# Turning the inverse row sums as eight rows and spreading them by on-chip transfers

**Profile.** The page is one execution under the profiler, slowest core; times in us unless marked ns, Lnnn a source line. Parts: engine busy times, 40 slices in busy tenths (PEclk is TensorE's granted clock), DMA queues, the critical chain, the costliest instruction groups (busy, mean ns, idle before and its releaser), DMA issues. The chain is left out here.

```text
span 895.7 us, 22501 instructions
## 1 busy us (share of the span) xinstructions
PE 828.4 (92%) x8495; PEld 688.8 (77%) x8495; DVE 670.5 (75%) x1871; ACT 591.1 (66%) x1798; POOL 398.2 (44%) x358
## 2 busy tenths in 40 slices
PE   8899999999999999999999999999999988599375
PEld 7787888888788878887888788878887768477163
DVE  4786566887888788878887888788878748377055
ACT  3588667866786678677967796779677741045342
POOL 3644332366336633663457346724672442146300
PEclk9799999999999999999999999999999999899699
DMA  8812030204020301120001000100020379592485
GB/s 308 278 42 72 1 95 2 72 21 127 15 67 30 78 21 53 46 59 2 2 4 27 1 2 4 27 2 2 3 27 2 128 210 326 132 269 72 170 305 205
DMA packets 51403, 74.11 MB, mean 83 GB/s; under 512 B 10675, under 2 KB 43811, under 8 KB 51168
## 3 DMA queue, kind: packets, MB, share of 16 engines
q1 hardware_dynamic: 38400, 61.69, 21.1%
q10 hardware_dynamic: 7088, 6.88, 3.8%
q0 software_dynamic: 5808, 4.09, 1.6%
HBM read 50.49 MB, written 34.66 MB: 95 GB/s over the span
## 5 line engine op out<-in xcount | busy, mean ns | idle before, releaser
L660 ACT ACTIVATE probs<-sc,neg_max 128x256 f32<-128x256 f32 x512 | 236.6, 492 | 6.1 <-DVE neg_max L812 5.5
L604 ACT ACTIVATE probs_t<-tb 128x512 f32<-128x512 f32 x256 | 139.6, 594 | 101.6 <-PE tb L1345 100.3
L518 POOL TENSOR_TENSOR rope_a<-rope_a,rope_b 128x512 f32<-128x512 f32 x80 | 103.1, 1289 | 224.0 <-DVE rope_b L799 224.0
L805 DVE TENSOR_REDUCE row_max<-sc 128x4 f32<-128x1024 f32 x128 | 156.0, 1219 | 35.3 <-PE sc L1333 35.3
L1345 PE MATMUL tb<-ident,probs 128*128 128x128 f32 x1024 | 139.2, 277 | 9.5 <-issue 5.5
L1345 PEld LDWEIGHTS tb<-ident,probs 128*128 128x128 f32 x1024 | 111.9, 141 | 22.5 <-issue 13.7
L1359 PE MATMUL tb<-probs_t,v 128*64 128x256 f32 x1024 | 124.6, 385 | 0.0
L1382 PE MATMUL op<-wo,heads_t 128*128 128x256 f32 x512 | 122.2, 382 | 0.8 <-DVE heads_t L835 0.8
L205 POOL TENSOR_TENSOR q_t<-rope_a,q_t 128x512 fp32r<-128x512 f32 x64 | 82.7, 1292 | 89.4 <-ACT q_t L637 89.3
L660 ACT ACTIVATION_READ_ACCUMULATOR probs<-sc,neg_max 128x1 f32 x512 | 115.5, 226 | 0.0
L1333 PE MATMUL sc<-k_t,q_t 32*128 32x256 f32 x3072 | 110.8, 289 | 0.0
(11 more groups left out here) (207 smaller groups left out, 1436.5 us busy)
## 6 DMA issues: line engine op xcount, KB each, us to landing
expert_rows_out<-zero SPq DMA_DIRECT2D x8, 1536.0 KB, 6.5
w_gate_up<-in_w_gate_up SPq DMA_DIRECT2D x16, 768.0 KB, 9.8
gathered<-expert_rows_out SPq DMA_DIRECT2D x8, 1536.0 KB, 8.6
w_down<-in_w_down SPq DMA_DIRECT2D x16, 384.0 KB, 12.6
expert_rows_in<-zero SPq DMA_DIRECT2D x1, 3264.0 KB, 12.9
mod_b<-modulation ACTq DMA_DIRECT2D x8, 384.0 KB, 6.5
rows<-expert_rows_in SPq DMA_DIRECT2D x13, 192.0 KB, 9.0
w_raw<-in_wqkv SPq DMA_DIRECT2D x8, 256.0 KB, 8.4
```

The costliest lines, as they stand in the source:

```text
L518: nc.gpsimd.tensor_tensor(rope_a[:, job.par], rope_a[:, job.par], rope_b[:, job.par], ALU.add).then_inc(roped, 1)
L604: nc.scalar.activation(dst, tb[bank][:, :], ACT.Copy).then_inc(drained[bank], 1)
L660: nc.scalar.activation(probs[:, par, i, h], sc[:, h, i], ACT.Exp, bias=neg_max[:, par, i, h:h + 1], accum_out=row_sum[:, par, i, h:h + 1]) ...
L805: nc.vector.tensor_reduce(row_max[:, par, :, heads].rearrange("p i h -> p h i"), sc[:, heads], AX.X, ALU.max)\
```

**Timings so far.**

| what | value |
|---|---|
| median of three runs | 903.36 us |
| the profiled execution: its own time, its span | 897.51 us, 895.7 us |
| TensorE matmul busy | 828.4 us (92%) |
| VectorE busy | 670.5 us (75%) |
| ScalarE busy | 591.1 us (66%) |
| GpSimd busy | 398.2 us (44%) |
| 300 to 600 us: TensorE, VectorE, ScalarE busy | 294.11, 250.97, 226.89 us |
| the same stretch: granted TensorE clock, DMA share | 1.00, 0.08 |

**Reference program.**

```python
scores = jnp.einsum('bquh,bkuh->buqk', q, k)            # 256 x 256 a head
scores = jnp.where(sw_mask[None, None, :, :], scores, NEG)
sink_logits = jnp.broadcast_to(sinks[None, :, None, None], (b, H, s, 1))
combined = jnp.concatenate([scores, sink_logits], axis=-1)
probs = jax.nn.softmax(combined.astype(jnp.float32), axis=-1)
attn = probs[..., :-1]
out = jnp.einsum('buqk,bkuh->bquh', attn, v)
return jnp.einsum('bquh,uhm->bqm', out, Wo) + bo
```

**Patch.** VectorE's inverses (eight numbers for each of 128 queries) are turned by one transpose to eight rows of 128, right behind P1 instead of ahead of the product with the values; the order of the units becomes P0, P1, SUMS, P2, P3, PV. VectorE copies the eight rows to `inv_t`, between its two row-maxima passes, and SyncE sends each row with one transfer to the 64 partitions and 128 columns of `sums_t` that it belongs to, eight transfers a step. The heads product waits for these transfers. The widening copy and the copy-out on ScalarE are gone, and so is `inv_wide`. The row sums and sink exponentials are laid out in the order of the rows.

```diff
-        names += [f"P{h}" for h in range(R)] + ["SUMS", HEADS_UNIT]
+        names += ["P0", "P1", "SUMS", "P2", "P3", HEADS_UNIT]
...
-        inv_wide = sb("inv_wide", [P, NT, R, D])
...
+        inv_sum = sb("inv_sum", [P, 2, R * NT])
+        inv_t = sb("inv_t", [R * NT, P])
...
+            def spread_inverse(n):
+
+                await_drained(sp, n + 1, "SUMS")
+                if n > 0:
+                    sp.wait_ge(heads_done, n)
+                for row in range(R * NT):
+                    c, at = row // R, row % R * P
+                    sp.dma_start(sums_t[c * D:(c + 1) * D, at:at + P].unsqueeze(1),
+                                 inv_t[row:row + 1].unsqueeze(1).to_broadcast((1, D, P))).then_inc(sums_in, 16)
+
             def step(n, b, l):
+                if exists(n - 1):
+                    spread_inverse(n - 1)
...
-            def widen_inverse(n, par):
-
-                act.wait_ge(inv_done, n + 1)
-                nc.scalar.activation(inv_wide[:], inv_sum[:, par].unsqueeze(3).to_broadcast((P, NT, R, D)),
-                                     ACT.Copy).then_inc(inv_wide_done, 1)
...
-            def sums_out(n):
-                if n > 0:
-                    act.wait_ge(heads_done, n)
-                copy_out(n + 1, "SUMS", sums_t[:])
...
-                    widen_inverse(n - 1, 1 - par)
...
-                    sums_out(n - 1)
...
-                nc.vector.reciprocal(inv_sum[:, par], row_sum[:, par]).then_inc(inv_done, 1)
+                nc.vector.reciprocal(inv_sum[:, par], row_sum[:, par].rearrange("p c m i -> p (c m i)")).then_inc(inv_done, 1)
+
+            def turned_sums(n):
+                bank = await_full(dve, n + 1, "SUMS")
+                nc.vector.tensor_copy(inv_t[:], tb[bank][0:R * NT, 0:P]).then_inc(drained[bank], 1)
 
             def heads_out(n):
 
                 product = await_full(dve, n + 1, HEADS_UNIT)
-                await_drained(dve, n + 1, "SUMS")
+                dve.wait_ge(sums_in, 16 * R * NT * (n + 1))
...
+                    if pair == 0 and exists(n - 1):
+                        turned_sums(n - 1)
...
-            def turn_inverse(n):
-                pe.wait_ge(inv_wide_done, n + 1)
+            def turn_sums(n, par):
+
+                pe.wait_ge(inv_done, n + 1)
+                if tickets.after_values[n + 1, "SUMS"]:
+                    pe.wait_ge(heads_done, n)
                 bank = claim(n + 1, "SUMS")
-                for m in range(2):
-                    for i in range(NT):
-                        last = nc.tensor.transpose(tb[bank][:, m * S + i * P:m * S + (i + 1) * P],
-                                                   inv_wide[:, i, 2 * m:2 * m + 2].rearrange("p h d -> p (h d)"), ident[:])
-                last.then_inc(filled[bank], 1)
+                nc.tensor.transpose(tb[bank][0:R * NT, 0:P], inv_sum[:, par], ident[:]).then_inc(filled[bank], 1)
...
                     for h in range(2):
                         turn_probs(n - 1, 1 - par, h)
+                    turn_sums(n - 1, 1 - par)
...
-                    turn_inverse(n - 1)
```

More of the change, by code:

```diff
@@ L247, in attention @@
         sink_arg = sb("sink_arg", [P, 2, NT, R])
-        sink_exp = sb("sink_exp", [P, 2, NT, R])
-        row_sum = sb("row_sum", [P, 2, NT, R])
-        inv_sum = sb("inv_sum", [P, 2, NT, R])
+        sink_exp = sb("sink_exp", [P, 2, 2, R // 2, NT])
+        row_sum = sb("row_sum", [P, 2, 2, R // 2, NT])
+        inv_sum = sb("inv_sum", [P, 2, R * NT])
+        inv_t = sb("inv_t", [R * NT, P])
         gate_a = sb("gate_a", [P, 1, M])
@@ L327, in attention @@
             sem(n) for n in ("scores_done", "row_max_done", "neg_max_done", "sink_arg_done", "probs_done", "sink_exp_done"))
-        total_done, inv_done, inv_wide_done, heads_done, op_done = (
-            sem(n) for n in ("total_done", "inv_done", "inv_wide_done", "heads_done", "op_done"))
+        total_done, inv_done, sums_in, heads_done, op_done = (
+            sem(n) for n in ("total_done", "inv_done", "sums_in", "heads_done", "op_done"))
         attn_read, bo_step, x1_done, norm_step, h2_scaled, h2_mult, h2_done = (
@@ L660, in exps @@
                     nc.scalar.activation(probs[:, par, i, h], sc[:, h, i], ACT.Exp, bias=neg_max[:, par, i, h:h + 1],
-                                         accum_out=row_sum[:, par, i, h:h + 1]).then_inc(probs_done, 1)
+                                         accum_out=row_sum[:, par, h % 2, h // 2, i:i + 1]).then_inc(probs_done, 1)
             def exp_sink(n, par):
                 act.wait_ge(sink_arg_done, n + 1)
-                nc.scalar.activation(sink_exp[:, par], sink_arg[:, par], ACT.Exp).then_inc(sink_exp_done, 1)
+                nc.scalar.activation(sink_exp[:, par].rearrange("p c m i -> p i m c"),
+                                     sink_arg[:, par].rearrange("p i (m c) -> p i m c", c=2), ACT.Exp).then_inc(sink_exp_done, 1)
             def norm2_scale(b):
@@ L701, in step @@
                 now = unit(n, "first")
-                if exists(n - 1):
-                    widen_inverse(n - 1, 1 - par)
                 if ffn and l == 1:
```

**Outcome.** New time over old: 1.256, so slower.

The changed kernel takes 1132.89 us (median of four runs, 1125.40 to 1137.34) against 901.62 us before (four runs beside them): 1.256 times as long, 95% interval 1.247 to 1.264. That is 231 us more. Runs that lie more than 1.5% above the fastest of the same kernel are left out of all comparisons here. The profiled execution took 1137.34 us, its span is 1135.5 us.

What follows compares the result with a forecast made beforehand. The prediction took TensorE's time in a step, with waits newly put into its order, as what counts; -8 us (plain steps), +10 us (second norm) and +3 us (late transfers) made about +5 us: 908 us, range 886 to 930.

Steps and rivals of the forecast that it cites:

- plain steps: TensorE's ordinary attention steps: a net win of 0.15 us each, over 56 steps -8 us.
- the step of the second norm: Each later batch's step scaling the second norm: projection starts about 2 us later, +1.5 us net, seven times, +10 us.
- late transfers: SyncE's eight row transfers a step, expected to land near 429.3, before the heads product at 429.66; 3 us in all.
- a saving of 0.45: TensorE, each step: four widened transposes (0.60 us) give way to one of about 0.15 us; some 28 us in all.
- a wait of 0.3 for the bank of P0: TensorE, plain step: the small transpose behind P1 stalls about 0.3 us until ScalarE has copied P0 out.
- strongest other way: P0 stall hidden, transfers never waited for: 0.45 us come through in most steps, kernel takes about 885 us.

**Why the prediction was wrong.**

The forecast was 908 us, between 886 and 930, as the sum of -8 us (plain steps), +10 us (the step of the second norm) and +3 us (late transfers). Measured were 1132.89 us against 901.62: the rows of inverse sums reach `sums_t` about 4 us too late, and waiting for them costs 184 of the 231 us.

**The main cause, and the term that failed: the transfers.** They had been given 3.8 us for eight issues of 0.48 us and 1.5 us for the landing of the last, 5.3 us in all, in time for the product that uses them (the heads product), with another microsecond to spare. In a step of the changed kernel the issues took 6.13 us and the product started 10.5 us after the copy of the eight rows (median of all steps 10.7). With the transfers left in place but nobody waiting for them the product started 6.7 us after the copy and the kernel took 949.11 us, so the wait for the late rows is 184 of the 231 us.

Why they were late: the forecast took both numbers from transfers of another kind. The 1.5 us was the landing of one transfer alone, into device memory, which reads 96 partitions once each. Here one partition's 512 B are read 64 times, and then those of its neighbour. The profile shows 25 GB/s for that, with 11 pieces on their way at a time that took 222 ns each (median); in a run of four transfers, with two pieces on their way, a piece took 27 ns and 44 GB/s were moved. So the pieces waited for something else than the issues or the engines' own work. The order of the transfers decides: with the eight issued so that successive ones read partitions four apart, and nothing else changed, 49 to 51 GB/s were moved, the product started 7.3 us after the copy, and the kernel took 980.80 us instead of 1132.89. The same order also writes the two halves of the partitions in turn, and no run separates the two; a transfer of the kernel before that moved at least 43 GB/s into partitions 0 to 63 speaks for the side that is read. The Trainium skill bears on it in its page "SBUF — State Buffer", section "Door 1: The DMA port swizzle": four neighbouring partitions share one of SBUF's 16 DMA ports, and it states 27.6 GB/s, at 1 MiB, for partitions 0 to 3 alone. The trace agrees, with 24 to 25 GB/s for rows that lie in partitions 0 to 3, or 4 to 7, and about twice that when both groups are read at once. The issue was mis-sized as well, 0.60 us in the median for the 0.48 of the row that the forecast used; it was 0.60 us in either order, so the low rate isn't what lengthens it.

**How a late row becomes 3 us of TensorE's time.** The forecast saw only that the heads product needs the rows. It also holds the bank that the product of the values was written to, and P1, the turning of the second head's probabilities in the next step, takes that bank. So TensorE stands at P1 (120 us in 49 steps), ScalarE behind it, and the next eight rows leave later too, because their transpose comes behind P1. Rows, product, P1, transpose, copy and rows again form a loop: at least 10.3 us from the copy to the product, and 2.2 to 5.0 us from the product's start to the end of the next copy. From one copy to the next no step took less than 12.7 us, where steps took 9.5 to 13 us before the change. Behind a standstill of 3.14 us TensorE's granted clock was 0.50, and eight transposes took 1.91 us instead of 1.09. What the clock costs by itself wasn't settled: a run that kept TensorE busy with fillers raised the clock from 0.91 to 0.95 and took 35 us more, with fillers that took 3.0 us where nothing had been waited for.

**Both effects right, their balance wrong: plain steps.** The forecast gave them -0.15 us each, a saving of 0.45 less a wait of 0.3 for the bank of P0. Without any transfers five of the seven plain steps of a batch took about 0.28 us more, one 0.06 more and one 0.36 less. In a step of the first kind the saving was 0.44, and the wait and the small transpose took 0.60 and 0.12. It had been reckoned from the modelled end of P1 (1.09 us for eight transposes), while the next instruction used to start 0.84 us after the first of them: the work that the wait pushes back begins earlier than the matmuls' modelled ends say. In the whole kernel the change without its transfers costs 37 us (934.86 against 898.31), of which the profiles put 21 in the steps. The forecast had +2 us for the two kinds of step together, so it missed 19 us here, and 181 with its +3 us for late transfers.

**Right: the step of the second norm.** Forecast +1.5 us, measured +1.62 without transfers. In such a step TensorE stood 1.94 us before the small transpose, waiting for ScalarE's late copy of P0, which the projection no longer covers.

**Not seen at all: what stands behind the transfers on SyncE.** The first expert weights are issued by the same engine, after the rows of the last steps. Before the change they went out at 706.86 us, 8 us before the last scores start, after it at 944.86, 29 us behind that point. Issued by ScalarE instead, with the last scores at the same time, the stretch behind them fell from 219.5 to 205.5 us and the kernel took 1123.18 us; that is one run, and the changed kernel's own four runs lie 12 us apart. Traffic that nobody waits for costs 14 us (949.11 against 934.86 without transfers), and by the profiles nearly all of it lies behind the last scores, not in the steps.

The forecast gave slower by over 1% a chance of 0.38, below that of no change (0.40), and named as its strongest other way a time of 885 us. The way that mattered, rows that come later than a step allows, lay on the other side and had 3 us in its sum.

**What to carry to other kernels.**

Before giving a small on-chip transfer a landing time, ask which partitions it and its neighbours in time read and write, not only how many bytes they move: eight transfers of 32 KB took 10.5 us here in one order and 7.3 us in another. When data that an engine waits for is moved to a slower way, follow what that engine holds meanwhile (here a bank, and through it the whole next step), and what else is queued behind the new instructions on the issuing engine. And a unit put right behind another that uses the same few banks pays for the read-out that a longer unit in between used to hide.

**What the runs showed of the hardware that was not expected.**

- A high busy share of the DMA engines doesn't mean throughput: 0.7 at 25 GB/s, 0.14 at 44 GB/s and 0.77 at 51 GB/s, for transfers of the same 512 B pieces. The share adds up the time that pieces are on their way, waiting included: 27 ns a piece in one run, 222 ns in another (medians).
- Rows of partitions 0 to 3, sent one after another to the same 64 partitions, moved at 25 GB/s; with rows of partitions 4 to 7, sent to the other 64, in between they moved at 49 to 51 GB/s.
- A transfer that reads one row for 64 partitions left 16 small packets beside its pieces; one that reads two rows as `(2, 64, 128)` left 2, with 2.2 pieces on their way at a time. Merging transfers that way makes fewer issues but seems to put the work on two engines, which no run tests.
- An issue that makes 64 pieces took 0.60 us in the median, one of 32 pieces 0.59 us, one of 128 pieces 0.91 us, with single ones of 64 and 128 pieces up to 2.3 and 3.2 us.
